# Row maxima of a windowed attention split in two bf16 parts before the transpose, sent by one DMA, and first scores five pair-steps ahead

**Profiler page.** One profiled execution on the slowest core, in us unless ns is written; L12 is line 12 of the kernel. 1 busy time (PEld: TensorE's weight loads), 2 busy tenths in 40 slices (PEclk: granted clock), 3 DMA queues, 4 the chain that ended last, 5 costly groups with the idle time before them and its releaser, 6 DMA issues.

```text
span 226.8 us, 10661 instructions
## 1 busy us (share of the span) xinstructions
PE 202.2 (89%) x4600; PEld 120.9 (53%) x4600; DVE 164.7 (73%) x253; ACT 149.4 (66%) x217; POOL 128.3 (57%) x116
## 2 busy tenths in 40 slices
PE   0888789999899979997999999999969999989884
PEld 0844434655566546655665666466646666443221
DVE  3896855767688666876897887777747767866874
ACT  7465457846686656766766885857636765577883
POOL 7775698272448942987389578624651083150850
PEclk9999958999999988999999999999999999999999
DMA  6816457544523540444246224513541000000233
GB/s 206 245 55 178 123 176 221 157 135 128 173 70 97 185 143 13 138 149 145 75 153 204 66 95 128 160 57 108 155 145 31 7 4 9 1 3 0 94 140 139
DMA packets 24294, 25.57 MB, mean 113 GB/s; under 512 B 3556, under 2 KB 21732, under 8 KB 24164
## 3 DMA queue, kind: packets, MB, share of 16 engines
q1 hardware_dynamic: 23496, 24.16, 34.2%
q10 hardware_dynamic: 752, 0.74, 1.2%
HBM read 16.24 MB, written 8.39 MB: 109 GB/s over the span
## 4 chain that ended last, share of the span: by engine, by line
issue 40%; POOL 38%; PE 8%; DVE 5%; ACT 4%; DMA 2%; ACTq 1%; POOLq 1%; DVEq 0%
POOL rstd L376 17%; POOL X L406 4%; POOL parts L394 4%; POOL yn L386 3%; POOL xc L368 3%; POOL X L411 3%; PE ps L974 3%; DMA X<-x_tok 2%; ACT q_rows L741 1%; POOL mean L356 1%; ACT k_rows L741 1%; POOL var L362 1%; PE pq L974 1%; DVE negm L524 1%; PE pav L1004 1%
## 5 line engine op out<-in xcount | busy, mean ns | idle before, releaser
L524 DVE TENSOR_REDUCE negm<-ps 128x8 f32<-128x1024 f32 x64 | 78.1, 1223 | 30.2 <-PE ps L908 29.6
L736 ACT ACTIVATE prob<-ps 128x1024 f32<-128x1024 f32 x64 | 65.5, 1023 | 31.2 <-PE ps L937 28.9
L376 POOL TENSOR_TENSOR rstd<-var,neghalf 128x16 f32<-128x16 f32 x16 | 47.4, 2963 | 16.0 <-DVE var L489 15.1
L922 PE MATMUL ps<-rel_j,id_b 96*32 96x512 bf16 x512 | 40.6, 388 | 2.7 <-DVE negm L524 1.6
L957 PE MATMUL pav<-prob,va 128*32 128x128 f32 x1024 | 42.0, 281 | 0.5 <-issue 0.5
L937 PE MATMUL ps<-q_rows,k_rows 64*64 64x128 bf16 x1024 | 27.4, 226 | 7.2 <-DMA q_rows<-m_mid 7.1
L957 PEld LDWEIGHTS pav<-prob,va 128*32 128x32 f32 x1024 | 24.4, 110 | 13.2 <-issue 6.8
L937 PEld LDWEIGHTS ps<-q_rows,k_rows 64*64 64x64 bf16 x1024 | 16.8, 108 | 26.3 <-issue 14.9
L908 PEld LDWEIGHTS ps<-k_rows,q_rows 64*64 64x64 bf16 x1024 | 22.5, 109 | 7.0 <-issue 0.9
L908 PE MATMUL ps<-k_rows,q_rows 64*64 64x128 bf16 x1024 | 25.6, 219 | 0.0
L884 PE MATMUL ps<-rel_i,ident_b 64*64 64x512 bf16 x256 | 25.4, 386 | 0.0
(11 more groups left out here) (134 smaller groups left out, 320.1 us busy)
## 6 DMA issues: line engine op xcount, KB each, us to landing
slots<-parts SPq DMA_DIRECT2D x21, 256.0 KB, 2.9
q_rows<-slots SPq DMA_DIRECT2D x42, 128.0 KB
k_rows<-slots SPq DMA_DIRECT2D x40, 128.0 KB
X<-x_tok SPq DMA_DIRECT2D x8, 256.0 KB, 3.9
y_tok<-res SPq DMA_DIRECT2D x7, 256.0 KB, 2.0
q_rows<-m_hi SPq DMA_DIRECT2D x32, 4.0 KB
q_rows<-m_mid SPq DMA_DIRECT2D x32, 4.0 KB
bias_parts<-rel_parts SPq DMA_DIRECT2D x3, 128.0 KB
```

Of the source, the lines that this page charges most:

```text
L376: pool.tensor_tensor(rstd[:, i, :], var[:, i, :], neghalf[:], ALU.pow).then_inc(rstd_done[i], 1)
L524: dve.tensor_reduce(dst, first_home(j)[:].rearrange("p (a u n) -> p a u n", u=2, n=TOK), AX.X, ALU.max, negate=True).then_inc(max_done, 1)
L736: act.activation(prob[:, j % NPROB, :], ps2[:], ACT.Exp).then_inc(exp_done, 1)
L922: pe.matmul(ps2[32 * c:32 * (c + 1), 512 * e:512 * (e + 1)], id3_b[0:96, :], rel_j[0:96, c, e].unsqueeze(2).to_broadcast([96, 2, 2, TOK]), ...
```

**Old kernel.**

| | before |
|---|---|
| time, median of 3 runs | 230.57 us (229.99 to 231.49) |
| the profiled execution's own time | 228.56 us |
| its span in the trace | 226.8 us |
| TensorE matmul busy | 202.2 us (89%) |
| VectorE busy | 164.7 us (73%) |
| ScalarE busy | 149.4 us (66%) |
| GpSimd busy | 128.3 us (57%) |
| bytes moved by DMA | 25.57 MB |

**Task.**

```python
y = _layernorm(x, g1, b1)
y = jnp.roll(y, (-SH, -SW), axis=(1, 2))                  # shift 2, 2
xw = windows(y)                                           # (B * NWIN, 128, 32)
q, k, v = split_heads(xw @ qkv_w + qkv_b)
attn = jnp.einsum('bhid,bhjd->bhij', q * SCALE, k) + bias[None] + mask
attn = softmax(attn, axis=-1)
o = jnp.einsum('bhij,bhjd->bhid', attn, v) @ proj_w + proj_b
x = x + unwindow_and_unshift(o)
z = _layernorm(x, g2, b2)
return x + gelu(z @ fc1_w + fc1_b) @ fc2_w + fc2_b
```

**Modification.** The maxima are split into a bf16 high part and a bf16 remainder while they still stand on the 128 token rows (`m_parts`, 32 columns); a single bf16 matmul against the bf16 identity turns both, ScalarE copies the 32 rows out of PSUM to `m_rows`, and one DMA sends them. The turn stands at the head of the step, ahead of the weighted values, except in steps -2 and 0. First scores run five steps ahead instead of four from step 2 on. On the SyncE queue the gathers of the HIGH part for the queries and of the MID part for the keys each move one step later. Waits on the old semaphores are exchanged for waits on the new ones throughout.

```diff
@@
         negm = sb("negm", [128, 2, 16])
-        m_hi = sb("m_hi", [16, 2, TOK], bf16)
-        m_mid = sb("m_mid", [16, 2, TOK], bf16)
+        m_parts = sb("m_parts", [128, 2, 32], bf16)
+        m_rows = sb("m_rows", [32, 2, TOK], bf16)
         prob = sb("prob", [128, NPROB, 1024])
@@
+        def ahead(p):
+            if p < 2:
+                return range(p + LEAD, p + LEAD + 1 + (p == 1))
+            return range(p + LEAD + 1, min(p + LEAD + 2, PAIRS))
+
@@
                 b, wx = k // GW, k % GW
-                for at, t, done in ((AUX, m_hi, mhi_done), (AUX + 32, m_mid, mmid_done)):
-                    sp.wait_ge(done, k + 1)
-                    sp.dma_start(q_rows[at:128:64, b % NBUF, wx * 1024:(wx + 1) * 1024],
-                                 t[:, k % 2, :]).then_inc(d_m[k % 2], 16)
+                sp.wait_ge(mrow_done, k + 1)
+                sp.dma_start(q_rows[AUX:128:32, b % NBUF, wx * 1024:(wx + 1) * 1024],
+                             m_rows[:, k % 2, :]).then_inc(d_m[k % 2], 16)
@@
                 if s == 0 and 2 <= b + 1 < B:
+                    gather(sp, b + 1, MID, 1)
                     gather(sp, b + 1, LOW, 0)
@@
                         scatter(n, MID)
-                        gather(sp, n, HIGH, 0)
                     if s == 6:
                         scatter(n, LOW)
+                        gather(sp, n, HIGH, 0)
+                    if s == 7:
                         gather(sp, n, HIGH, 1)
-                    if s == 7:
                         gather(sp, n, MID, 0)
-                        gather(sp, n, MID, 1)
             for m in range(B - 1):
@@
                 k = j // 2
-                if j % 2 == 0:
-                    after(dve, mT_done, k - 1)
                 dve.wait_ge(s1_done, j + 1)
-            def middle_max(k):
+            def split_max(k):
+                dve.wait_ge(max_done, 2 * k + 2)
+                after(dve, mT_done, k - 1)
+                hi, mid = (m_parts[:, k % 2, :].rearrange("p (e t i) -> p e t i", e=2, t=2)[:, :, t] for t in range(2))
+                full = negm[:, k % 2].rearrange("p (e i) -> p e i", e=2)
+                dve.tensor_copy(hi, full).then_inc(mhi_done, 1)
                 dve.wait_ge(mhi_done, k + 1)
-                after(dve, d_m[k % 2], 32 * (k // 2))
-                dve.tensor_tensor(m_mid[:, k % 2, :], Q1[0:16, 0:TOK], m_hi[:, k % 2, :],
-                                  ALU.subtract).then_inc(mmid_done, 1)
+                dve.tensor_tensor(mid, full, hi, ALU.subtract).then_inc(mmid_done, 1)
@@
             row_max(1)
+            split_max(0)
             variances(first_norm(2))
-            middle_max(0)
             row_max(2)
             row_max(3)
+            split_max(1)
             remainder(1, 0, pav[:])
@@
                     scale(second_norm(b - 1))
-                if p % 2 == 0 and 0 <= (p + 2) // 2 < GROUPS:
-                    middle_max((p + 2) // 2)
-                if 0 <= p < PAIRS - LEAD:
-                    row_max(p + LEAD)
+                for j in ahead(p):
+                    row_max(j)
+                    if j % 2 == 1:
+                        split_max(j // 2)
                 if s == 4 and b == B - 1:
@@
-            def high_max(k):
+            def max_rows(k):
                 act.wait_ge(mT_done, k + 1)
-                after(act, d_m[k % 2], 32 * (k // 2))
-                act.activation(m_hi[:, k % 2, :], Q1[0:16, 0:TOK], ACT.Copy).then_inc(mhi_done, 1)
+                after(act, d_m[k % 2], 16 * (k // 2))
+                act.activation(m_rows[:, k % 2, :], Q1[0:32, 0:TOK], ACT.Copy).then_inc(mrow_done, 1)
@@
                 if p % 2 == 0 and 0 <= (p + 2) // 2 < GROUPS:
-                    high_max((p + 2) // 2)
+                    max_rows((p + 2) // 2)
                 if 0 <= p < PAIRS:
...
@@
             def transpose_max(k):
-                pe.wait_ge(max_done, 2 * k + 2)
+                pe.wait_ge(mmid_done, k + 1)
                 if k:
-                    pe.wait_ge(mmid_done, k)
+                    pe.wait_ge(mrow_done, k)
                     pe.wait_ge(va_done, min((2 * k + 1) // PPI + 1, B))
                     pe.wait_ge(yT_done, 2)
-                pe.transpose(Q1[0:16, 0:TOK], negm[:, k % 2, :], P("ident")).then_inc(mT_done, 1)
+                pe.matmul(Q1[0:32, 0:TOK], m_parts[:, k % 2, :], ident_b[:], start=True, stop=True).then_inc(mT_done, 1)
@@
                 if j % 2 == 0:
-                    pe.wait_ge(d_m[k % 2], 32 * (k // 2 + 1))
+                    pe.wait_ge(d_m[k % 2], 16 * (k // 2 + 1))
                 for hh in range(2):
...
...
@@
                     project_v(b + 1)
+
+                if p > 0 and p % 2 == 0 and (p + 2) // 2 < GROUPS:
+                    transpose_max((p + 2) // 2)
@@
                     bias_s2(p)
-                if p % 2 == 0 and 0 <= (p + 2) // 2 < GROUPS:
+                if p in (-2, 0):
                     transpose_max((p + 2) // 2)
@@
                     scores_s2(p)
-                if 0 <= p < PAIRS - LEAD:
-                    bias_s1(p + LEAD)
                 if p == 0:
                     transpose_first(n, Q0)
-
-                if 0 <= p < PAIRS - LEAD:
-                    scores_s1(p + LEAD)
+                for j in ahead(p) if p >= 0 else ():
+                    bias_s1(j)
+                    scores_s1(j)
                 if p == PAIRS - 2:
```

More of the change, by code:

```diff
@@ L151, in swin_kernel @@
         s1_done, max_done, mT_done = sem("s1_done"), sem("max_done"), sem("mT_done")
-        mhi_done, mmid_done = sem("mhi_done"), sem("mmid_done")
+        mhi_done, mmid_done, mrow_done = sem("mhi_done"), sem("mmid_done"), sem("mrow_done")
         s2_done, exp_done, av_done = sem("s2_done"), sem("exp_done"), sem("av_done")
@@ L851, in project_v @@
             def project_v(n):
-                pe.wait_ge(mmid_done, max(PPI * n // 2, 1))
+                pe.wait_ge(mrow_done, max(PPI * n // 2, 1))
                 for g in range(NG):
@@ L965, in fc1 @@
                     pe.wait_ge(max_done, PAIRS)
-                    pe.wait_ge(mmid_done, GROUPS)
+                    pe.wait_ge(mrow_done, GROUPS)
                     pe.wait_ge(va_done, B)
@@ L1085, in _ @@
                     if s == 1:
-                        pe.wait_ge(mmid_done, (p - 1 + 2) // 2 + 1)
+                        pe.wait_ge(mrow_done, (p - 1 + 2) // 2 + 1)
                         project_qk(n, (Q0, Q1))
```

**Forecast.** TensorE was taken to set the pace in most of the attention, and the DMA of the maxima once per image. Turn 4 plus DMA wait 5 gave 9 us, less 2 discounted: 230.6 - 7 = about 223.5 us, range 219.0 to 229.5.

**After the run.** New time over old: 0.964, so faster.

The kernel became faster. Beside the kernel before, the changed one took 222.38 us (222.24 to 222.54, four runs) against 231.03 us; the ratio is 0.964 with an interval of 0.960 to 0.968. In a second group of runs, beside the experiments, it took 223.16 us (222.14 to 223.56) against 231.29 us: ratio 0.969, 0.962 to 0.976. Runs over 1.5% above the fastest of their kernel are left out of every ratio here, but not of the medians, so a ratio isn't the quotient of two medians.

What follows compares the result with a forecast made beforehand.

Steps and rivals of the forecast that it cites:

- The step on the DMA wait: Ahead of second scores: about four issues off SyncE's queue before the maxima's send, saving 5 of TensorE's 7.1 us wait.
- The step on the turn: Turn of the maxima on TensorE: one bf16 matmul at a third of 277 ns, 5 us in all, 4 counted.
- The step that failed: Split of the maxima on VectorE: two small operations replace one and count as nothing.
- The discount of 2 us for waits elsewhere: Taken off the 9 us sum for waits that come up elsewhere in the kernel.
- The other side: Image's first scores: gathers landing 1.5 us late in seven images cost 10 us, about 232 us; slower by over 1%: 0.08.

**Why the prediction was right, and where it was not.**

**The sum and its range.** Predicted were 223.5 us, 219.0 to 229.5; measured were 222.38 and 223.16 us. The main cause of the gain is that TensorE stopped waiting for the DMA of the maxima at the third step of the images. There it waited 6.6 us in five waits before (7.1 us in six with one elsewhere) and not at all after, and with the waits went the half clock that one of them left behind (below).

**The step on the DMA wait (5 of 7.1 us): right in its mechanism, too small in size, and incomplete.** The prediction held that SyncE's queue makes the maxima late, and counted about four issues of 0.54 to 0.6 us off it. The queue was the cause: ahead of the five waits before, the high part had lain ready for 3.8 to 4.7 us when SyncE sent it. The prediction left out that a gather at the head of the queue also waited for its own scatter to land, 12.7 us in six waits, with the sends of the maxima behind it; with nothing but the new gather order 1.4 us of that were left. The table is from one trace of each kernel; the order is that of the gathers, and the three rows ahead of the last are the changed kernel with the parts put back that they name. Its first column is when the maxima for the third step are sent, counted from the exponential two steps ahead of it, as the mean of the second to the seventh image; its second is TensorE's whole wait for the maxima.

```
                                              send, us    wait, us    time, us
kernel before                                   3.54         7.1        228.29 to 231.29
only the new gather order                       2.88         4.4        223.75
old order, two DMAs, turn after the bias        3.50         8.4        228.42
old order, two DMAs, turn at the head           3.05         2.7        227.27
old order, one DMA, turn at the head            2.05         0.6        222.77
changed kernel                                  0.97         0.4        222.38, 223.16
```

The turn at the head mostly has the maxima ready 0.56 us sooner (0.65 us ahead of that exponential instead of 0.09). But with one DMA and the old gather order they then still lay 0.8 to 4.2 us until they were sent, so this isn't by itself what ends the wait. By the column of the sends the single DMA brings 1.0 us, the gather order 0.7 to 1.1 us and the turn at the head 0.45 us; by the wait the turn brings most (8.4 to 2.7 us), but the 8.4 us come from an execution of 230.06 us, where two others of the same kernel took 226.7 us. Which lever does most stays open. That they don't add is shown: the new gather order alone shortened the third steps by 3.8 us together, the rest of the change alone by 4.7 us, and both by 4.5 us.

**The step on the turn (4 us, from 0.17 us a turn): right in size, not in its working, and then given back.** The prediction had the bf16 matmul take a third of the 277 ns of the fp32 one; its record is 229 ns long. But the next group starts 0.01 us behind it instead of 0.21 us. In an image in which neither kernel waits for maxima, the four steps with a turn took 0.18 to 0.19 us less each in the changed kernel without the split than before, an estimate of 5 us over the 28 such steps of seven images. The whole image took 20.50 us before and 19.40 us without the split, 1.10 us less. This holds, besides the turn's kind and place, the first scores five ahead and one small subtraction less on VectorE, which no run separates. In the changed kernel the same image took 21.05 us.

**The step that failed: "VectorE's two small operations replace one and count as nothing".** They cost over 5 us. Leaving them out of the changed kernel gave 217.20 us, against 222.77 us on the same chip for the changed kernel with its gathers in the old order. The old subtraction read PSUM and took 0.24 to 0.28 us each time, 8.7 us in all. The new pair reads and writes SBUF. An operation of it takes 0.176 us by itself, but 25 of the 64 took 0.20 us or more, up to 1.21 us: each of these began during a GpSimd operation and ended within 0.05 us of it. In all they are 29.2 us, of which some 11 would be left at 0.176 us each. No run separates what this stretch costs from what the operations cost at their own length. VectorE stood at 16.22 of 20 us before, between 125 and 145 us, and at 18.83 us after, so there was little room: the turn waited for the split, and the row maxima came later. The timeline of the changed kernel shows two of them:

```profile
86.86 1.22 DVE L526 TENSOR_REDUCE negm<-ps 128x8 f32<-128x1024 f32 x1
87.15 1.05 POOL L372 TENSOR_TENSOR xc<-X,mean 128x512 f32<-128x512 f32 x1
...
88.11 0.17 DVE L534 CAST m_parts<-negm 128x16 bf16<-128x16 f32 x1
88.16 1.16 POOL L398 TENSOR_TENSOR parts<-rest,parts 128x512 bf16<-128x512 f32 x1
...
88.32 1.02 DVE L536 TENSOR_TENSOR m_parts<-negm,m_parts 128x16 bf16<-128x16 f32 x1
```

```profile
93.33 1.05 POOL L390 TENSOR_TENSOR yn<-xc,rstd 128x512 f32<-128x512 f32 x1
93.56 0.85 DVE L534 CAST m_parts<-negm 128x16 bf16<-128x16 f32 x1
...
94.44 0.17 DVE L536 TENSOR_TENSOR m_parts<-negm,m_parts 128x16 bf16<-128x16 f32 x1
```

The subtraction that started at 88.32 ended at 89.34, the GpSimd operation beside it at 89.32; the cast that started at 93.56 ended at 94.41, the GpSimd operation at 94.38. The row maximum at 86.86, which reads PSUM, ran beside a GpSimd operation and took its usual 1.22 us.

The Trainium skill, page "SBUF — State Buffer", section "Who interferes with whom", has the rule for this: a copy or cast in a two-port mode, or a tensor_tensor with both inputs in SBUF (against a GpSimd operation that reads SBUF), waits for a GpSimd operation that began first, for its whole length, and a tensor_reduce never does. With that rule both timelines agree: the cast and the subtraction end within 0.03 us of the GpSimd operation, and the reduction keeps its 1.22 us. The same trace has one place that doesn't: a cast and a subtraction at 27.61 and 27.82 us took 0.17 us each, although a GpSimd operation on 16 columns (`rstd`) is recorded from 25.40 to 28.30 us.

**The discount of 2 us for waits elsewhere: the right kind, too small.** The fourth exponential started 3.21 us later than before, although the first started 0.74 us earlier. At the step that catches up from four to five pairs ahead, the second first scores waited 3.1 us for a row maximum, and TensorE's granted clock then fell to half. The windows there, length, then PE, PEld, DVE, ACT and POOL busy, granted clock, DMA share and GB/s, of the changed kernel and then of the kernel before:

```profile
34.00:36.00 2.00, 0.00 (x0) 0.00 (x0) 1.28 (x2) 2.00 (x3) 1.86 (x3) 0.83 1.00 243
36.00:38.00 2.00, 1.07 (x20) 0.59 (x20) 1.93 (x3) 0.71 (x2) 1.92 (x3) 0.50 0.93 274
```

```profile
30.00:32.00 2.00, 1.62 (x21) 1.04 (x20) 0.14 (x1) 0.92 (x3) 2.00 (x3) 0.50 0.44 148
32.00:34.00 2.00, 1.81 (x8) 0.31 (x8) 1.27 (x2) 0.73 (x1) 2.00 (x2) 0.50 0.71 218
34.00:36.00 2.00, 2.00 (x48) 0.94 (x44) 0.75 (x1) 0.91 (x2) 1.77 (x4) 0.58 0.94 260
```

TensorE did nothing from 34 to 36 us and had a clock of 0.50 (1.2 GHz) behind it. But the kernel before has a stretch at half clock too, from 28 to 36 us, and by the granted clocks of the windows from 26 to 46 us both come to some 6.8 us at half clock. So the clock's fall is not new, only its place is, and how much of the loss is the wait and how much the place of the slow stretch stays open. With the catch-up in step 3 instead of step 1 (and the turn of step 2 after the bias) the kernel took 225.27 us, so that place is no better. What four pairs ahead would cost or bring with all the rest was not tried and stays open.

**The other side (gathers that land too late, 232 us) didn't come true** in the changed kernel: TensorE waited for them 0.4 us in one trace and 1.1 us in another. The danger was real, though: without the split, where all is faster, it is 3.1 us in three waits.

**How the terms come together,** from the two traces: 4.5 us in the third steps and 2.0 in the three steps behind one of them, 2.8 net from turn, split and all else in all other steps, less 4.0 lost between the first exponential and the fourth, plus 0.7 gained ahead of it. That makes 6.1 us (with rounding), the difference of the spans. The medians differ by 2 us more, as executions of the kernel before are often longer than the one in its trace. Errors of both signs, not exact terms, put the prediction within 1.1 us, which is partly luck: the DMA term was too small, and the cost of the split, over 5 us, was missing.

**What to carry to other kernels.**

When a small transfer is late, look first whether its data or its queue is late, and list all that stands ahead of it on the queue, the landings that those entries wait for among it; two levers on one wait needn't add. A small VectorE operation with its operands in SBUF is to be costed at up to the length of the GpSimd operation beside it (1.2 us here), not at its own 0.176 us. The one that read PSUM stayed at 0.24 to 0.28 us, and folding the rounding into the row maximum left that at its 1.22 us. In a softmax the subtracted maximum cancels, so it needn't be exact: the rounded one alone was the fastest kernel here.

**What the runs showed of the hardware.**

A wait of TensorE below two microseconds can cost more than itself. In the kernel before, the second scores at 82.47 us had waited 1.58 us, and the windows behind them (length, then PE, PEld, DVE, ACT and POOL busy, granted clock, DMA share and GB/s) show:

```profile
80.00:82.00 2.00, 0.89 (x21) 0.27 (x9) 1.33 (x4) 1.08 (x3) 1.68 (x2) 1.00 0.47 141
82.00:84.00 2.00, 1.53 (x46) 1.04 (x50) 0.55 (x1) 1.06 (x2) 0.69 (x1) 0.86 0.47 132
84.00:86.00 2.00, 2.00 (x40) 1.07 (x36) 1.33 (x2) 0.24 (x1) 0.00 (x0) 0.50 0.49 159
86.00:88.00 2.00, 2.00 (x52) 1.51 (x44) 0.90 (x1) 1.70 (x3) 0.00 (x0) 0.78 0.00 0
```

The granted clock fell from full (2.4 GHz) to 0.50 (1.2 GHz), and the next two steps took 3.36 and 3.00 us, where the same steps of the next image took 2.16 and 2.65 us: 1.55 us on top of the wait. The length of the wait alone doesn't decide it: a wait of 1.23 us one image later and one of 1.76 us, ahead of 169.12 us, left the clock at 1.00 in the same trace, and so did one of 2.35 us in the kernel with two DMAs and the turn after the bias:

```profile
60.00:62.00 2.00, 0.00 (x0) 0.00 (x0) 0.21 (x1) 0.14 (x1) 1.81 (x2) 1.00 0.41 124
62.00:64.00 2.00, 1.81 (x58) 1.37 (x62) 0.90 (x1) 1.30 (x2) 0.00 (x0) 1.00 0.55 163
```

That the clock falls behind some such waits and not behind others is a likely reason, not a shown one, why the kernel before scatters by 12 us (225.72 to 237.69) and the one with two DMAs and the turn at the head by 7 us (223.78 to 230.57), but the changed one by 1.4 us in eight runs. Against it stands that the kernel before with only the new gather order still waited 4.4 us, never left full clock after 36 us in its trace, and scattered by 1.1 us in four runs.
